# Per-node sums of an edge attention: held in PSUM over a node tile instead of added up in SBUF

## What was changed

The sums of a node tile stay in one of three PSUM banks, by the tile's number modulo three, and all products of the tile add to that bank. A table made on VectorE gives each pair its bank, the next tile's bank and the bank of the tile before. After the two products of a pair, TensorE writes zeros to the next tile's bank by a product of one row of bf16, and ScalarE copies the bank of the tile before into `acc`, each for every pair. VectorE's addition per pair goes; its rescaling by `Fs` acts on PSUM and moves from the step after the group's first sum to the step of that sum, which waits for it. The clearing of `acc` by GpSimd goes too.

```diff
-            pool.wait_ge(s_("n1_a"), NB)
-            pool.memset(acc[:, :], 0.0).then_inc(s_("acc_0"), 1)
...
+            def before_out(v):
+                if v % U == 0:
+                    _, at = nc.values_load_multi_w_load_instructions(
+                        before_at[:, v:v + U], engines=[ET.Activation], min_val=SUMS, max_val=SUMS + 1024,
...
+                    _, to = nc.values_load_multi_w_load_instructions(
+                        before_tile[:, v:v + U], engines=[ET.Activation], min_val=0, max_val=NB - 1,
...
+                if v > 0:
+                    act.wait_ge(s_("a_sum"), v)
+                    act.wait_ge(s_("a_copy"), v)
+                act.copy(acc[:, ds(held_to[v % U] * ACCW, WW)], PSA[:, bass.ds(held_at[v % U], WW)]
+                         ).then_inc(s_("a_copy"), 1)
...
                 if joined and r == 2:
                     rescale_out(g)
+                if 0 <= s - LAG < NP:
+                    before_out(s - LAG)
...
                 pe.wait_ge(s_("a_weigh"), v + 1)
                 pe.wait_ge(s_("a_tail"), v + 1)
-                if v > 1:
-                    pe.wait_ge(s_("a_add"), v - 1)
-                ps = PS[4 + v % 2][:, 0:WW]
-                pe.matmul(ps, ohr[:, v % OHR, 0], sums_in[:, v % 2, 0], start=True, stop=False)
-                pe.matmul(ps, ohr[:, v % OHR, 1], sums_in[:, v % 2, 1], start=False, stop=True
-                          ).then_inc(s_("a_sum"), 1)
+                if v % GP == 0:
+                    joined_to(pe, "scaled", v // GP + 1)
+                ps = PSA[:, bass.ds(held_now[2 * (v % (U // 2)) + 1], WW)]
+                pe.matmul(ps, ohr[:, v % OHR, 0], sums_in[:, v % 2, 0], start=False, stop=True,
+                          skip_group_check=True)
+                pe.matmul(ps, ohr[:, v % OHR, 1], sums_in[:, v % 2, 1], start=False, stop=True,
+                          skip_group_check=True).then_inc(s_("a_sum"), 1)
+                if v > 0:
+                    pe.wait_ge(s_("a_copy"), v)
+                pe.matmul(PSA[:, bass.ds(held_next[v % U], WW)], bpick[0:1, P:2 * P], bpick[0:1, 0:WW], start=True, stop=True)
...
-            def pair_add(v):
...
-                to = acc[:, ds(tile * ACCW, WW)]
-                dve.tensor_tensor(to, to, PS[4 + v % 2][:, 0:WW], ALU.add).then_inc(s_("a_add"), 1)
+            def group_rescale(g):
+                v = g * GP
+                at = dve.value_load(rows4[:, 2 * v + 1:2 * v + 2], min_val=SUMS, max_val=SUMS + 1024)
+                joined_to(dve, "Fs", g + 1)
                 if v > 0:
+                    dve.wait_ge(s_("a_sum"), v)
+                else:
+                    dve.wait_ge(s_("a_clear"), 1)
+                kept = PSA[:, bass.ds(at, VW)].rearrange("p (h d) -> p h d", d=HW)
+                dve.tensor_tensor(kept, kept, Fs[:, :, None].to_broadcast([P, H, HW]), ALU.mult
+                                  ).then_inc(j_sem["scaled"], 1)
...
                 if 0 <= s - LAG < NP:
                     pair_weigh(s - LAG)
-                if s - LAG - 1 >= 0:
-                    pair_add(s - LAG - 1)
+                    if (s - LAG) % GP == 0:
+                        group_rescale((s - LAG) // GP)
```

More of the change, by code:

```diff
@@ L240, in gnn_kernel @@
         iota_f = sb("iota_f", [P, 512])
+        next_at = iota_f[0:1, P:P + NP].bitcast(I32)
         dstl = sb("dstl", [P, T])
-        rows4 = sb("rows4", [1, 4 * T], I32)
+        rows4 = sb("rows4", [1, 4 * T + P // 2], I32)
         bs_row = [rows4[:, 0:T], rows4[:, T:2 * T]]
@@ L250, in gnn_kernel @@
         kz3 = kz.rearrange("p (t c) -> p t c", c=2)
-        assert 2 * T2 + NK <= 3 * T
+        before_at = rows4[:, T + 2 * T2 + NK:T + 2 * T2 + NK + NP]
+        assert T + 2 * T2 + NK + NP <= 4 * T + P // 2
+        tile_slot = rows4[:, 0:T].rearrange("p (v c) -> p v c", c=2)
         tile_end = sb("tile_end", [1, NB], I32)
@@ L295, in gnn_kernel @@
         dg = spare[:, 7 * P + 2 * FW:8 * P + 2 * FW]
-        assert X_CUT > 0 and SLOTS_KV * KW + 8 * P + 2 * FW <= NG_ROWS + 2 * NWT * P + NB * D
+        before_tile = spare[0:1, 8 * P + 2 * FW:8 * P + 2 * FW + NP].bitcast(I32)
+        assert X_CUT > 0 and SLOTS_KV * KW + 8 * P + 2 * FW + NP <= NG_ROWS + 2 * NWT * P + NB * D
         raw = A[:, :]
@@ L326, in gnn_kernel @@
         prod_row = gru[0:1, 0:T]
+        third, rest3 = gru[0:1, 0:NP].bitcast(I32), gru[0:1, NP:2 * NP].bitcast(I32)
         sums_in = workf[:, :].rearrange("p (s j n) -> p s j n", s=2, j=2)
@@ L352, in gnn_kernel @@
         PS = [PSA[:, 512 * i:512 * (i + 1)] for i in range(8)]
+        SUMS = 512 * 4
+        LAST_SUMS = SUMS + 512 * ((NB - 1) % 3)
+        JT = PS[7][:, 256:256 + P]
         kf = S[0:1, 0:T2]
@@ L514, in _ @@
                                         ).then_inc(kv_in[slot // 2], 16)
-            pool.wait_ge(s_("a_add"), NP)
+            pool.wait_ge(s_("a_red"), NP)
             pool.iota(iota_w, [[1, GW]], base=0, channel_multiplier=0).then_inc(s_("b_iota"), 1)
@@ L613, in _ @@
             joined_to(sp, "F", GROUPS)
+            sp.wait_ge(s_("a_copy"), NP - U + 1)
             sp.dma_start(X[:, X_CUT:], tab_x[:, X_CUT:]).then_inc(s_("x_back"), 16)
@@ L749, in pair_tail @@
                 act.copy(sums_in[:, v % 2, :, VW:], ty[:, g % 2, at:at + 2, :]).then_inc(s_("a_tail"), 1)
+            def before_out(v):
+                if v % U == 0:
+                    _, at = nc.values_load_multi_w_load_instructions(
+                        before_at[:, v:v + U], engines=[ET.Activation], min_val=SUMS, max_val=SUMS + 1024,
+                        skip_runtime_bounds_check_because="the table holds the three banks of sums",
+                        bass_reorder=False)
+                    _, to = nc.values_load_multi_w_load_instructions(
+                        before_tile[:, v:v + U], engines=[ET.Activation], min_val=0, max_val=NB - 1,
+                        skip_runtime_bounds_check_because="the column is clamped when the table is made",
+                        bass_reorder=False)
+                    held_at[:], held_to[:] = at, to
+                if v > 0:
[3 more added lines that the diff above has]
+                         ).then_inc(s_("a_copy"), 1)
+            held_at, held_to = [], []
             def factors(g):
@@ L782, in nodes_out @@
                     joined_to(act, "flag", g)
-                act.mul(turned_n, PS[6][:, 0:P], BIG / P).then_inc(j_sem["nodes"], 1)
+                act.mul(turned_n, JT, BIG / P).then_inc(j_sem["nodes"], 1)
             act.wait_ge(s_("x_tail"), 16)
-            for s in range(-3, NP + LAG + 2):
+            act.wait_ge(s_("a_tab"), 2)
+            for s in range(-3, NP + LAG):
                 g, r = s // GP - 1, s % GP
@@ L804, in _ @@
                     rescale_out(g)
+                if 0 <= s - LAG < NP:
+                    before_out(s - LAG)
+            act.wait_ge(s_("a_sum"), NP)
+            act.wait_ge(s_("a_copy"), NP)
+            act.copy(acc[:, (NB - 1) * ACCW:NB * ACCW], PSA[:, LAST_SUMS:LAST_SUMS + WW]).then_inc(s_("a_copy"), 1)
             def n2_turned(b, r, turn):
@@ L1070, in pair_pick @@
                           ).then_inc(s_("a_pick"), 1)
+            held_now, held_next = [], []
             def pair_sum(v):
+                if v % (U // 2) == 0:
+                    _, held_now[:] = nc.values_load_multi_w_load_instructions(
+                        rows4[:, 2 * v:2 * v + U], engines=[ET.PE], min_val=0, max_val=SUMS + 1024,
+                        skip_runtime_bounds_check_because="tiles are clamped and the slots come from the tiles",
+                        bass_reorder=False)
+                if v % U == 0:
+                    _, held_next[:] = nc.values_load_multi_w_load_instructions(
+                        next_at[:, v:v + U], engines=[ET.PE], min_val=SUMS, max_val=SUMS + 1024,
+                        skip_runtime_bounds_check_because="the table holds the three banks of sums",
+                        bass_reorder=False)
                 pe.wait_ge(s_("a_weigh"), v + 1)
                 pe.wait_ge(s_("a_tail"), v + 1)
-                if v > 1:
-                    pe.wait_ge(s_("a_add"), v - 1)
-                ps = PS[4 + v % 2][:, 0:WW]
-                pe.matmul(ps, ohr[:, v % OHR, 0], sums_in[:, v % 2, 0], start=True, stop=False)
-                pe.matmul(ps, ohr[:, v % OHR, 1], sums_in[:, v % 2, 1], start=False, stop=True
-                          ).then_inc(s_("a_sum"), 1)
+                if v % GP == 0:
[8 more added lines that the diff above has]
+                pe.matmul(PSA[:, bass.ds(held_next[v % U], WW)], bpick[0:1, P:2 * P], bpick[0:1, 0:WW], start=True, stop=True)
             def turn_nodes(g):
@@ L1084, in turn_nodes @@
                 if g > 0:
-                    joined_to(pe, "diff", g)
-                pe.transpose(PS[6][:, 0:P], dg, ident[:, :]).then_inc(j_sem["node"], 1)
+                    joined_to(pe, "Fs", g)
+                pe.transpose(JT, dg, ident[:, :]).then_inc(j_sem["node"], 1)
```

(60 more changed lines are left out.)

## The computation

```python
x = _layernorm(x + _L0_gnn_ref(x, src, dst, edge_weight, ...))
x = _layernorm(x + _L1_gnn_ref(x, edge_attr_8, ..., src, dst))
x = _layernorm(x + _L2_gnn_ref(x, ..., src, dst, edge_type_16))
x = _layernorm(x + _L3_gnn_ref(x, edge_index, ...))

def _L1_gnn_ref(nfeat, attn_bias, Wq, Wk, Wv, Wo, src, dst):
    ...
    attn = jnp.einsum('ehd,ehd->eh', k[src], q[dst])
    attn = attn + attn_bias
    m = jax.ops.segment_max(attn, dst, num_segments=n)
    a = jnp.exp(attn - m[dst])
    s = jax.ops.segment_sum(a, dst, num_segments=n)
    a = a / s[dst]
    out = jax.ops.segment_sum(v[src] * a[:, :, None], dst, num_segments=n)
    return out.reshape(n, FEAT) @ Wo.T
```

## Where the time went without the edit

| what | value |
|---|---|
| time, median of 3 runs | 3344.83 us (3344.5 to 3352.2) |
| the profiled execution's own time | 3346.67 us |
| its span in the trace | 3345.0 us |
| busy in the span: PE (TensorE matmuls) | 2567.2 us, 77% |
| DVE (VectorE) | 1950.6 us, 58% |
| ACT (ScalarE) | 944.1 us, 28% |
| POOL (GpSimd) | 1292.7 us, 39% |
| from 1400 to 1800 us, inside the attention: PE, DVE, ACT busy | 306.0, 341.9, 201.9 us |
| the chain that ended last: PE, DVE, issue | 46%, 20%, 11% of the span |

### One profiled run, no edit

One profiled execution on the slowest core, in us unless ns is written; L12 is line 12 of the kernel. 1 busy time (PEld: TensorE's weight loads), 2 busy tenths in 40 slices (PEclk: granted clock), 3 DMA queues, 4 the chain that ended last, 5 costly groups with the idle time before them and its releaser, 6 DMA issues.

```text
span 3345.0 us, 48467 instructions
## 1 busy us (share of the span) xinstructions
PE 2567.2 (77%) x10109; PEld 1609.4 (48%) x10111; DVE 1950.6 (58%) x5629; ACT 944.1 (28%) x2558; POOL 1292.7 (39%) x1595
## 2 busy tenths in 40 slices
PE   1057777775997877777777776777769999989998
PEld 1034444343775655555555554323336665446654
DVE  5856666764664348888888887777760004550003
ACT  1012222221001345555555541355520003550000
POOL 0747777776552045555555540000002220003443
PEclk7568878888998989999999996677889998999998
DMA  3044432223883156666655561133324541007886
GB/s 108 0 121 108 111 106 96 101 97 114 259 258 118 49 167 158 159 158 160 158 157 158 159 146 74 56 125 124 127 91 143 148 141 55 1 1 231 264 280 221
DMA packets 311980, 443.78 MB, mean 133 GB/s; under 512 B 178514, under 2 KB 217392, under 8 KB 310998
## 3 DMA queue, kind: packets, MB, share of 16 engines
q0 software_dynamic: 100144, 332.85, 33.0%
q1 hardware_dynamic: 207640, 105.25, 11.4%
q10 hardware_dynamic: 3982, 3.24, 0.3%
HBM read 326.29 MB, written 121.27 MB: 134 GB/s over the span
## 4 chain that ended last, share of the span: by engine, by line
PE 46%; DVE 20%; issue 11%; DMA 10%; POOL 8%; ACT 4%; SPq 2%; DVEq 0%; POOLq 0%; ACTq 0%
PE PSA L981 16%; DMA tab_m<-arena,posi 6%; POOL tab_m L484 5%; PE PSA L1078 5%; PE PSA L1079 4%; DVE S L1760 4%; PE PSA L1068 3%; PE PSA L1069 3%; PE PSA L936 3%; PE PSA L961 3%; DMA arena<-tab_m 2%; PE PSA L1184 2%; DVE S L1761 2%; PE PSA L1186 1%; DVE work L1651 1%
## 5 line engine op out<-in xcount | busy, mean ns | idle before, releaser
L527 POOL DMA_DIRECT2D arena<-tab_A x375 | 201.4, 537 | 1085.7 <-PE PSA L981 618.6
L512 POOL DMA_INDIRECT arena<-tab_kv,srci x464 | 438.7, 945 | 368.2 <-DVE work L1651 266.5
L484 POOL DMA_INDIRECT tab_m<-arena,posi x464 | 452.5, 975 | 181.0 <-issue 94.3
L1008 PE MATMUL PSA<-arena,ohT 128*128 x928 | 361.8, 481 | 44.0 <-DVE arena L1431 25.3
L1431 DVE TENSOR_SCALAR arena<-PSA,rec 128x256 f32<-128x256 f32 x464 | 223.9, 483 | 174.1 <-DMA tab_m<-arena,posi 161.8
L673 ACT COPY ohT<-PSA 128x128 f32<-128x128 f32 x464 | 123.0, 265 | 626.5 <-PE PSA L999 619.3
L981 PE MATMUL PSA<-arena 128*128 128x384 f32 x1000 | 274.6, 438 | 6.8 <-DMA arena<-tab_A 6.8
L981 PE MATMUL PSA<-arena,Q 128*128 128x384 f32 (+1 forms) x1000 | 276.9, 436 | 2.6 <-DMA arena<-tab_A 1.3
L1184 PE MATMUL PSA<-S 128*128 128x320 bf16 x544 | 204.5, 376 | 95.8 <-DVE S L1761 58.8
L1760 DVE TENSOR_SCALAR S<-gru,cells 128x640 bf16<-128x640 f16 x544 | 209.7, 386 | 79.4 <-PE PSA L1186 76.8
L1078 PE MATMUL PSA<-work,S 128*128 128x280 f32 x464 | 182.0, 476 | 88.1 <-issue 59.8
(11 more groups left out here) (358 smaller groups left out, 4501.4 us busy)
## 6 DMA issues: line engine op xcount, KB each, us to landing
arena<-tab_A POOLq DMA_DIRECT2D x375, 320.0 KB
tab_A<-arena SPq DMA_DIRECT2D x125, 320.0 KB, 2.1
arena<-tab_m SPq DMA_DIRECT2D x224, 129.0 KB, 3.4
arena<-tab_m POOLq DMA_DIRECT2D x224, 129.0 KB
cells<-tab_m SPq DMA_DIRECT2D x544, 1.0 KB
rec<-tab_rec SPq DMA_DIRECT2D x464, 6.5 KB
tab_m<-arena,posi POOLq DMA_INDIRECT x464
arena<-tab_kv,srci POOLq DMA_INDIRECT x464
```

The source lines that it names most:

```text
L484: pool.indirect_dma_start(tab_m[0:E, :], bass.IndirectOffsetOnAxis(ap=posi[:, t:t + 1], axis=0), G[:, t % GR, :MW], None, bounds_check=E - ...
L512: pool.indirect_dma_start(arena[:, slot * KW:(slot + 1) * KW], None, tab_kv, bass.IndirectOffsetOnAxis(ap=srci[:, t:t + 1], axis=0)).then_ ...
L527: pool.dma_start(AB[:, i % NA, :], tab_A[i % NK // NB, i % NB]).then_inc(ab_in[i % NA], 16)
L1008: pe.matmul(PS[4 + r % PR][:, 0:D], ohT[:, r % 4, :], X[:, ds(tile * D, D)], start=True, stop=True).then_inc(s_("send_sel"), 1)
```

## Forecast, written ahead of the run

The loop of sum, one-hots, tail, sum, not VectorE, was taken to set the pace. 1.0 us more per group, 29 us, less 7 us, gave 3345 + 29 - 7 = 3367 us; predicted 3365 us, between 3325 and 3395 us.

## Measured

The kernel now needs 5.5% more time.

The changed kernel takes 3529.54 us (median of four runs, 3528.08 to 3533.73), the kernel before, beside it, 3346.65 us. The ratio is 1.0546, 95% interval 1.0528 to 1.0564: slower by 183 us, where 20 us were forecast.

A forecast was written before the change was run, and what follows sets the result against it.

The forecast's parts named there:

- zeroing product: TensorE, after each pair's sum: fits into 0.39 us of idle time at an estimated 0.15 us; paid in joins, about 0.4 us per group.
- the three joining steps of a group: Attention steps, three in each group of eight, where TensorE itself was said to be on the chain, so the zeroing product is paid.
- wait for the rescaling: Group's first sum waits for VectorE's factor and 0.43 us rescaling: 0.8 us of new wait per group, the bigger term.
- VectorE did not set the pace: Attention: VectorE is busiest, but removing its additions, 0.44 us per pair, 102 us in all, would not set a faster pace.
- The prediction's way to a faster kernel: VectorE's addition holds up the joins, 0.44 us in two steps per group, rescaling wait hidden: about 3315 us; chance of faster 0.22.
- The ordinary step: Attention steps outside the joins: the loop of sum, one-hots, tail, sum takes 2.66 us and stays untouched.
- The gain ahead of the loop: Before the attention loop: clearing of the sums, 5.9 us on the chain, comes off the time.
- a step dropped at the end: End of the attention: one step is dropped, gaining about 1 us.

## Looking back

### Why the prediction was wrong

**The main cause: a zeroing product of one row, behind every pair's sum, kept TensorE at 1.2 GHz for 13.6 us of each group of eight pairs instead of 3.5 us, and was itself longer than forecast.** The changed kernel takes 3529.5 us against 3346.7 us. Without the zeroing product it takes 3431 us, and with one of 128 rows in its place, as many columns into the same bank, 3436 us; in both the low stretch is back at 3.25 to 3.5 us. So the one row costs some 95 of the 183 us. The prediction gave the product a time and put that time on the path in the three joining steps of a group; that a product can change the speed of all the others was not in the sum. Not all of the 95 us is clock: by the times given below for the product, it is 0.25 us (full clock) to 0.31 us (half clock) longer than one of 128 rows, with what it does to the product behind it; in four steps of a group that is 1.1 us, an estimate of some 30 us; the other 60 us or so are the clock's.

Taken away one after the other, the one row (128 instead), the place of ScalarE's address loads (moved one step earlier) and the wait of a sum for the rescaling are worth 93, 7 and 68 us, and 15 us are left. These are prices in this order, and the 7 is uncertain.

Where the trace of the kernel before showed it: its clock was below full speed for about 14% of the attention, in one stretch per group behind the joins, so a change to the products there could change the recovery. Whether the array answers to the count of rows or to the gaps that such a product leaves around it was not told apart. The traces do show a difference in the loading of weights: ahead of the one-row product's weights TensorE's loading of weights (PEld) idles 0.5 us on average, counted in all 232 pairs, and ahead of those of 128 rows not at all.

The Trainium skill, "TensorE: Matmul & The Clock Gate", section "What's actually happening", says that the gate is set by how busy TensorE has been and that activity releases it. The trace of the kernel before agrees: the clock falls at or soon after breaks of 2.2 and 0.5 us in TensorE's work and is back after 2.9 to 4.6 us of it in 13 of 14 groups. In the changed kernel 5.4 us of unbroken work, with one one-row product in it, left the clock at 1.2 GHz, so time that the trace counts as busy does not tell by itself when the clock comes back. Nor do the breaks alone tell when it falls: in a kernel with 128 rows, ScalarE's address loads moved one step earlier and no wait for the rescaling, breaks of 2.2 and 0.6 us left the clock up in seven of the eleven groups read.

**The zeroing product was mis-sized, too.** It was put at 0.15 us, 0.4 us per group. At full clock it takes 0.22 us, and the turning (transposing) of a one-hot matrix behind it 0.26 instead of 0.11 us: 0.37 us together; at half clock 0.34 and 0.41 instead of 0.21, 0.54 us. In the ordinary steps this fits into the idle time of TensorE, as forecast. With 128 rows the product takes 0.12 us and the turning 0.11 us, at half clock 0.23 and 0.21 us. The Trainium skill, "TensorE: Matmul & The Clock Gate", section "Why this matters for your kernels", has a single product of 32 rows at the time of one of 128; no run here has 32 rows. With one row, and counted with what it does to the next product, the runs here show three times the time (0.37 against 0.12 us).

**The wait for the rescaling: the right mechanism, too small a price.** The first sum of a group now waits until VectorE has rescaled the open sums; 0.8 us per group were forecast, and TensorE idles 1.1 us there. With the wait alone taken out the kernel took 3490 us, 40 us less or 1.4 us per group, because the low stretch shrank too, to 9.1 us on average. The price depends on what else is in the kernel: with 128 rows and the loads moved, taking out the wait was worth 68 us (3430 to 3362 us; 48 us from the two fastest of those runs), and without it the clock did not fall at all in seven of the eleven groups read.

**A cost that was not seen.** Two tables of addresses are loaded by ScalarE once per group, 2.05 us of the chain, ahead of work that TensorE needs. In the changed kernel as it is they hide behind the slow TensorE; once the zeroing had 128 rows they stood on the chain. Moving them shortened that step by 0.8 us in the trace; in the time it could not be measured, as the runs spread over 26 us.

**VectorE did not set the pace: right.** Its additions, 0.44 us for each of 232 pairs, went, and the pace did not rise. With 128 rows, the loads moved, and the rescaling done on a scratch strip, so that no sum waits for it (and the sums are not rescaled), the kernel took 3362 us, still 15 us more than before, ratio 1.0044 (1.0027 to 1.0061). The prediction's way to a faster kernel was that the additions hold up the joins. The first two joining steps took 4.05 and 5.67 us with them; with the zeroing product left out, and no additions, they take 4.15 and 5.76 us. So the runs show nothing of it.

**The ordinary step was said to be untouched at 2.66 us; it takes 2.82 us.** The sum starts 0.24 us instead of 0.10 us after the copy that it waits for, and takes 0.03 us longer. It is not the zeroing product, with which alone the kernel before keeps its 2.66 us. New there is that the sum's place in PSUM comes from a register: the trace has a register instruction of 37 ns for each sum, between the wait and the load of the weights. That this is the reason was not tried. Over the five steps of a group outside the joins, 0.16 us each would make 23 us (5 x 29 x 0.16), more than the 15 us that are left; the better clock of that last kernel can hide the rest.

**The gain ahead of the loop did not come.** The clearing of the sums took 5.9 us on the chain, and the prediction took 7 us off for it and for a step dropped at the end. But without it the first gather started only 2.4 us earlier and the first product of scores 2.5 us, and 7.0 us more were lost behind the last sum, for a reason that is not known.

### What to carry to other kernels

Before a small product goes into TensorE's stream, look at the granted clock of that stretch: where it falls and recovers once per loop, the product's effect on the recovery can cost more than its own time, and a run with the same product over all 128 rows tells. A break moved into the stretch behind a fall is paid twice, as idle time and as a longer time at 1.2 GHz. And when one cause is mended, look at the chain again: register loads that were hidden behind a slow engine come out.

### What the runs showed of the hardware that was not expected

- A product of one row by 280 columns in bf16 takes 0.22 us at full clock and makes the f32 turning behind it 0.15 us longer; over 128 rows the same columns take 0.12 us and the turning does not suffer. The weights of the one-row product are loaded only after TensorE's loading of weights has idled 0.5 us on average; those of 128 rows are not.
- With that one-row product in every step TensorE stayed at 1.2 GHz through 5.4 us of unbroken work in every group read; with 128 rows it was back at 2.4 GHz after 3.0 us of work, without the product after 2.9 to 3.8 us.
- Loading 16 register values on ScalarE took 2.3 us in each group, 1.74 to 1.79 us for the first eight and 0.54 to 0.56 us for the second, 2.05 us of it on the chain; eight on TensorE took 0.59 us. Why the first eight take three times as long is not known.
